# Attention and routed feed-forward in one block, the last group's steps reordered, and half-filled products joined

## The edit

- The second attention and the feed-forward after it are programs of one block. In place of the meeting, each engine waits for named counts of the attention (`attended`) before it writes into what that engine or another read there.
- In `extras`, the last group's transposes (`NX 3`) go from slot 1 to slot 2 and its router transposes (`RT 3`) to slot 3, behind which the logits (`RL 3`) come; the splits of the shared down weights (`SD`) go from slots 0 and 1 to slots 1 and 2, other splits and transposes later, some (`SX 6`, `SX 7`, `X 3`) among the expert tiles.
- The shared network's last 64 gate and 64 up columns lie side by side, and one product has both as its 128 columns of weights.
- The shared network's sixth down step and the second part of an expert's down step put the high part in rows from 0 and the low part in rows from 64 (`DUP`), with the weights there twice. One product has high x high and low x high together, so that two products stand where three did. An expert's 176 rows are taken as 128 and 48 in place of 88 and 88: five products where there were six. VectorE writes the 48 columns of an expert's product twice (`GE`) and subtracts in two operations (`HT`).
- The last group's second adding of rows (`CB 3 1`) goes behind its last down products; `E` of the first half waits for its half of them (`half_down`), and the last group is stored in two halves.

The diff, without changes of indentation, cut:

```diff
@@ flamingo
-                attention(nc, core, layer, w, a, gate_up, norm, norm_ffn, packed, router)
+                if layer == 0:
+                    with nc.Block() as block:
+                        attention(nc, core, block, layer, w, a, gate_up, norm, norm_ffn, packed, router)
+                else:
+                    block = ctx.enter_context(nc.Block())
+                    attended = attention(nc, core, block, layer, w, a, gate_up, norm, norm_ffn, packed, router)
+                    routed_feed_forward(nc, core, block, a, out, gate_up, router, home, attended)
...
@@ SharedFront.columns
-        return [slice(half * I_SH + i * P, half * I_SH + min((i + 1) * P, I_SH)) for half in range(2)]
+        return [slice(2 * FULL, 2 * I_SH)] if i == SLOTS - 1 else [slice(half * FULL + i * P, half * FULL + (i + 1) * P) for half in range(2)]
@@ routed_feed_forward
     extras = {
-        0: ["NB 3 0", "NB 3 1", "NB 3 2", "NB 3 3", "SD 0", "SD 1", "SC 2 0", "SC 2 1", "SC 2 2", "SC 2 3"],
-        1: ["NX 3 0", "NX 3 1", "SD 2", "SD 3", "SD 4", "SD 5", "SE 0"],
-        2: ["X 1 0", "X 1 1", "RT 3", "SE 1"],
-        3: ["RL 3", "SE 2"],
+        0: ["NB 3 0", "NB 3 1", "NB 3 2", "NB 3 3", "SC 2 0", "SC 2 1", "SC 2 2", "SC 2 3"],
+        1: ["X 1 0", "X 1 1", "SD 0", "SD 1", "SD 2"],
+        2: ["NX 3 0", "NX 3 1", "SD 3", "SD 4", "SD 5"],
+        3: ["RT 3", "SE 0", "SE 1", "RL 3"],
...
-        10: ["X 3 0", "X 3 1", "SE 7"],
-        11: ["SX 0", "SX 1", "SX 2"],
-        12: ["SX 3", "SX 4"],
-        13: ["SX 5", "SX 6", "SX 7"],
-        18: ["CB 0 0"], 19: ["CB 0 1", "CB 1 0"], 20: ["CB 1 1"], 21: ["CB 2 0", "CB 2 1"], 22: ["CB 3 0"], 23: ["CB 3 1"],
+        10: ["SE 6", "SE 7"],
+        11: ["SX 0"],
+        12: ["SX 1", "SX 2"],
+        13: ["SX 3", "SX 4"],
+        14: ["SX 5"],
+        18: ["CB 0 0"], 19: ["CB 0 1", "CB 1 0"], 20: ["CB 1 1"], 21: ["CB 2 0", "CB 2 1"], 22: ["CB 3 0"],
...
-        if i >= 2:
+        if s == 3:
+            out += steps("D 0 0", "D 0 1")
+        elif i >= 2 and s != 2:
             out += steps(f"D {m} {i - 2}")
...
+        order += steps(*(["SX 6"], ["SX 7"])[j]) if j < 2 else []
+        order += steps(f"X {LAST} {j - 8}") if j in (8, 9) else []
...
-    order += finish(LAST) + steps(f"E {LAST} 0", f"E {LAST} 1")
+    order += finish(LAST) + steps(f"CB {LAST} 1", f"E {LAST} 0", f"E {LAST} 1")
...
+        sp.wait_ge(*attended["weights_used"])
             sp.dma_start(ds_raw[:, 0:full, :], shared[0:full * P].rearrange("(t p) d -> p t d", p=P)).then_inc(sem("ds_loaded"), 16)
-            sp.dma_start(ds_raw[0:tail, full, :], shared[full * P:I_SH]).then_inc(sem("ds_loaded"), 16)
+        for lane in (0, DUP):
+            sp.dma_start(ds_raw[lane:lane + tail, full, :], shared[full * P:I_SH]).then_inc(sem("ds_loaded"), 16)
...
+        def store(first, batches):
+            sp.dma_start(out_dram[first:first + batches].rearrange("b s d -> s b d"), core.x[:, first:first + batches, :]).then_inc(sem("stored"), 16)
...
+        for half in range(2):
+            sp.wait_ge(sem("out_freed"), 2 * G - 1 + half)
+            store(LAST * GB + 2 * half, 2)
...
+                    if i < SLOTS - 1:
+                        last = three_pass(nc, out_of(b), [v[:, s % 3, toks] for v in hs], [v[:, i, :] for v in ds], i == 0 and b % 2 == 0, False)
+                    else:
+                        nc.tensor.matmul(out_of(b), hs[0][:, s % 3, toks], ds[0][:, i, :], start=False, stop=False)
+                        last = nc.tensor.matmul(out_of(b), hs[0][:, s % 3, toks], ds[1][:, i, :], start=False, stop=b % 2 == 1)
...
+                three_pass(nc, out, [v[:, j % 2, 0:P] for v in ht], [v[:, 0, own] for v in de_flat], True, False)
+                nc.tensor.matmul(out, ht[0][0:STACK, j % 2, P:2 * P], de_flat[0][0:STACK, 1, own], start=False, stop=False)
+                last = nc.tensor.matmul(out, ht[0][0:STACK, j % 2, P:2 * P], de_flat[1][0:STACK, 1, own], start=False, stop=True)
...
+                nc.vector.tensor_tensor(e_hid[:, j % 2, 0:I_MOE], e_act[:, j % 2, :], g_bank[j % 2][:, I_MOE:2 * I_MOE], ALU.mult)
+                nc.vector.tensor_tensor(e_hid[:, j % 2, P + DUP:P + STACK], e_act[:, j % 2, P:I_MOE], g_bank[j % 2][:, I_MOE + P:2 * I_MOE],
+                                        ALU.mult).then_inc(sem("e_hid_ready"), 1)
...
+                nc.vector.tensor_tensor(ht[1][:, j % 2, 0:P], u_bank[j % 2][:, 0:P], f32(ht[0][:, j % 2, 0:P]), ALU.subtract)
+                twin = ht[0][DUP:STACK, j % 2, P:2 * P]
+                nc.vector.tensor_tensor(twin, u_bank[j % 2][DUP:STACK, P:2 * P], f32(twin), ALU.subtract).then_inc(sem("ht_ready"), 1)
```

More of the change, by code:

```diff
@@ L50 @@
 I_SH, I_MOE, E = 704, 176, 8
+REST = I_SH % P
+FULL = I_SH - REST
 NF0 = 2048
@@ new lines, in _, with load @@
+        @block.sync
+        def _(sp):
+            def load(g):
+                src = ctx_dram[bass.ds(g * GB, GB)].rearrange("b s c -> s b c")
+                sp.dma_start(ctx_raw[:, :, :], src).then_inc(sem("ctx_loaded"), 16)
+            load(0)
+            if L == 1:
+                router.load(sp)
+            with sp.Fori(1, G) as g:
+                sp.wait_ge(sem("cn_ready"), g)
+                load(g)
+            sp.wait_ge(filled["Q"], 4 * G * NQ)
+            if L == 0:
+                packed.load(sp)
+            else:
+                gate_up.load(sp, a)
@@ new lines, in _, with step @@
+        @block.gpsimd
+        def _(pool):
+            def step(part, g, name, i, j):
+                m = round_of(name, g, j)
+                if name in ROUTE:
+                    router.gpsimd_step(pool, name, m, i, None)
+                elif name == "LNF":
+                    norm_after.root(pool, 0)
+                elif name in ("LNA", "LM"):
+                    norm.root(pool, m)
+                elif name == "Rp":
+                    pool.wait_ge(sem("rden_ready"), nth(4, m, i))
+                    scale = rden[:, i % 2, :].unsqueeze(2).to_broadcast([P, QH, P])
+                    nc.gpsimd.tensor_tensor(probs[:, i % 2, :, :], probs[:, i % 2, :, :], scale, ALU.mult).then_inc(sem("probs_scaled"), 1)
+                elif name == "KN":
+                    pool.wait_ge(sem("k_ss_ready"), m + 1)
+                    nc.gpsimd.tensor_tensor(k_r[:, :], k_ss[:, :], core.half[:, :], ALU.pow).then_inc(sem("k_r_ready"), 1)
+                    pool.wait_ge(sem("k_r_ready"), m + 1)
+                elif name == "KH":
+                    pool.wait_ge(sem("k_copied"), nth(4, m, i))
+                    keys = k_raw[:, i, :].rearrange("p (h d) -> p h d", d=P)
+                    scale = k_r[:, i * QH:(i + 1) * QH].unsqueeze(2).to_broadcast([P, QH, P])
+                    nc.gpsimd.tensor_tensor(keys, keys, scale, ALU.mult).then_inc(sem("kh_ready"), 1)
+                elif name == "Qp":
+                    pool.wait_ge(sem("q_ss_ready"), nth(4, m, i))
+                    nc.gpsimd.tensor_tensor(q_r[:, (j + 1) % 2, i, :], q_ss[:, i, :], core.half[:, 0:QH], ALU.pow).then_inc(sem("q_norm_ready"), 1)
+            step.engine = pool
+            walk(step)
@@ L1115, in weights_hi @@
         if i == 0:
-            act.wait_ge(self.loaded, 16 * 3)
+            act.wait_ge(self.loaded, 16 * 6)
         for cols in self.columns(i):
@@ L1404 @@
 SLOTS = 6
-EI = I_MOE // 2
+DUP = 64
+TAIL = I_MOE - P
+STACK = DUP + TAIL
 TOGETHER = 3
@@ new lines, in _ @@
+    @block.sync
+    def _(sp):
+        sp.wait_ge(*attended["weights_used"])
+        full, tail = divmod(I_SH, P)
+        shared = a["L1_ffn_Ws_down"]
+        sp.dma_start(ds_raw[:, 0:full, :], shared[0:full * P].rearrange("(t p) d -> p t d", p=P)).then_inc(sem("ds_loaded"), 16)
+        for lane in (0, DUP):
+            sp.dma_start(ds_raw[lane:lane + tail, full, :], shared[full * P:I_SH]).then_inc(sem("ds_loaded"), 16)
+        down = a["L1_ffn_We_down"].rearrange("e p d -> p e d")
+        sp.wait_ge(sem("up_filled"), 4)
+        sp.dma_start(de_raw[:, 0, :, :], down[0:P]).then_inc(sem("de_loaded"), 16)
+        for lane, rows in ((0, TAIL), (TAIL, DUP - TAIL), (DUP, TAIL)):
+            sp.dma_start(de_raw[lane:lane + rows, 1, :, :], down[P:P + rows]).then_inc(sem("de_loaded"), 16)
+        sp.wait_ge(sem("table_ready"), 1)
+        sp.wait_ge(sem("up_filled"), SLOTS)
+        sp.wait_ge(router.rows_sent, 16 * (2 * B + E))
+        for j in range(TILES):
+            if j % TOGETHER == 0:
+                _, rows = nc.values_load_multi_w_load_instructions(
+                    row_i[0:1, j:min(j + TOGETHER, TILES)], [mybir.EngineType.SP], min_val=0, max_val=E * REGION - P,
+                    skip_runtime_bounds_check_because="the table holds rows of the experts' regions")
+            row = rows[j % TOGETHER]
+            if j >= 3:
+                sp.wait_ge(filled["XT"], j - 2)
+                sp.wait_ge(sem("dest_ready"), j - 2)
```

(142 more changed lines are left out.)

1090 lines of the change are left out of this document (456 added, 634 removed), and 8 rows, old and new, of the table extras.

## What the kernel has to compute

```python
x = x + tanh(g_xattn[1]) * L1_xattn(layernorm(x), ctx_1024, mask, ...)     # 16 heads, 8 of keys
x = x + tanh(g_ffn[1]) * L1_ffn(layernorm(x), ...)

def L1_ffn(x):                                                             # 2048 tokens
    probs = softmax(x @ W_router.T)                                        # 8 experts
    rw, sel = top_k(probs, 2)
    combine = zeros.at[token, sel].add(rw)
    sh = silu_and_mul(x @ Ws_gate_up, 704) @ Ws_down
    shared_out = sh * sigmoid(x @ W_sgate.T)
    h = silu_and_mul(einsum('th,ehi->eti', x, We_gate_up), 176)
    eo = einsum('eti,eih->eth', h, We_down)
    return shared_out + einsum('eth,te->th', eo, combine)
```

## The kernel as it stood

| what | value |
|---|---|
| median of 3 runs | 1374.88 us (1372.93 to 1376.32) |
| profiled execution: own time, span | 1379.76 us, 1377.8 us |
| TensorE products busy | 1289.3 us, 94% of the span |
| VectorE, ScalarE, GpSimd busy | 888.4 us (64%), 776.2 us (56%), 436.3 us (32%) |
| granted TensorE clock, mean | 0.978 |

### Profiler output for the unedited kernel

How to read it: one execution, slowest core, us unless ns; L and a number is a source line. 1 busy time by engine, 2 the same in 40 slices (tenths; PEclk the granted TensorE clock), 3 DMA queues, 4 the chain that set the end, 5 groups by cost and what they waited for, 6 DMA issues and landing times. The chain is left out here.

```text
span 1377.8 us, 23715 instructions
## 1 busy us (share of the span) xinstructions
PE 1289.3 (94%) x8242; PEld 1139.5 (83%) x8242; DVE 888.4 (64%) x2436; ACT 776.2 (56%) x2113; POOL 436.3 (32%) x420
## 2 busy tenths in 40 slices
PE   3799999999999879999999988999999998899998
PEld 3588888888888768888888877998988987789986
DVE  4688888888887656643433345667676767585647
ACT  3587777777777623322222257666666665455542
POOL 1365556545654433100000002222241332053430
PEclk8999999999999979999999989999999999899999
DMA  7000000000000400300000020000000024123433
GB/s 251 9 1 1 9 1 0 0 8 0 0 0 1 98 0 1 123 1 0 0 0 1 9 69 9 1 9 1 9 29 4 13 83 115 43 73 102 124 113 136
DMA packets 42771, 49.91 MB, mean 36 GB/s; under 512 B 13711, under 2 KB 35160, under 8 KB 41912
## 3 DMA queue, kind: packets, MB, share of 16 engines
q1 hardware_dynamic: 38888, 38.33, 9.2%
q0 software_dynamic: 3792, 10.40, 2.0%
HBM read 36.23 MB, written 12.49 MB: 35 GB/s over the span
## 5 line engine op out<-in xcount | busy, mean ns | idle before, releaser
L955 POOL TENSOR_TENSOR probs_a<-probs_a,rden_a 128x512 f32<-128x512 f32 x128 | 133.4, 1042 | 337.1 <-DVE rden_a L914 335.4
L96 PE MATMUL bank<-wvo_hi,pc_hi_a 128*128 128x256 f32 x512 | 153.7, 300 | 1.9 <-DVE pc_lo_a L921 1.9
L1308 ACT ACTIVATE act_g_f<-bank 128x512 f32<-128x512 f32 x64 | 38.3, 599 | 189.1 <-PE bank L98 189.1
L97 PE MATMUL bank<-wvo_lo,pc_hi_a 128*128 128x256 f32 x512 | 143.9, 281 | 0.0
L98 PE MATMUL bank<-wvo_hi,pc_lo_a 128*128 128x256 f32 x512 | 143.9, 281 | 0.0
L826 ACT ACTIVATE pc_hi_a<-bank 128x512 fp32r<-128x512 f32 x128 | 76.6, 599 | 107.1 <-PE bank L98 105.0
L1365 DVE TENSOR_TENSOR hid_f<-act_g_f,bank 128x512 f32<-128x512 f32 x64 | 44.0, 687 | 143.3 <-ACT act_g_f L1308 143.3
L817 ACT ACTIVATE probs_a<-bank,nbias_a,q_r_a 128x128 f32<-128x128 f32 x256 | 114.5, 474 | 21.5 <-DVE nbias_a L908 21.5
L917 DVE TENSOR_TENSOR pt_lo_a<-bank,pt_hi_a 128x512 fp32r<-128x512 f32 x128 | 87.7, 686 | 58.8 <-ACT pt_hi_a L823 58.1
L921 DVE TENSOR_TENSOR pc_lo_a<-bank,pc_hi_a 128x512 fp32r<-128x512 f32 x128 | 88.0, 688 | 45.5 <-ACT pc_hi_a L826 45.5
L96 PE MATMUL bank<-xt_hi_f,w_gu_hi_f 128*128 128x512 f32 (+1 forms) x256 | 101.9, 398 | 0.0
(11 more groups left out here) (292 smaller groups left out, 4017.5 us busy)
## 6 DMA issues: line engine op xcount, KB each, us to landing
xs_raw_f<-rows_in SPq DMA_DIRECT2D x39, 129.0 KB
q_raw_p<-in_L_xattn_Wq SPq DMA_DIRECT2D x4, 1024.0 KB, 8.8
y_tok_f<-rows_out SPq DMA_DIRECT2D x4, 1024.0 KB, 8.9
we_raw<-in_L_ffn_We_gate_up SPq DMA_DIRECT2D x2, 1408.0 KB, 12.0
o_raw_p<-in_L_xattn_Wo SPq DMA_DIRECT2D x1, 2048.0 KB, 10.3
x_sb<-in_x SPq DMA_DIRECT2D x4, 512.0 KB, 13.8
ctx_raw_a<-in_ctx SPq DMA_DIRECT2D x8, 256.0 KB, 2.8
o_early<-in_L_xattn_Wo SPq DMA_DIRECT2D x1, 2048.0 KB, 15.4
```

The costliest lines, as they stand in the source:

```text
L96: nc.tensor.matmul(out, w[0], x[0], start=start, stop=False)
L97: nc.tensor.matmul(out, w[0], x[1], start=False, stop=False)
L955: nc.gpsimd.tensor_tensor(probs[:, i % 2, :, :], probs[:, i % 2, :, :], scale, ALU.mult).then_inc(sem("probs_scaled"), 1)
```

## Forecast, written ahead of the run

The prediction took TensorE as nearly always busy (84.68 of 85 us over the expert tiles). Gaps 7.5, clock 2, products 9 and end 2 us sum to 20.5, taken as 18: 1357 us, range 1349 to 1366.

## On the chip

Change in run time: -1.2%.

The changed kernel takes 1358.78 us (median of 5 runs, 1354.66 to 1359.76) where the kernel before took 1375.03 us (5 runs beside it): 16.3 us less, ratio 0.9875 with the 95% interval 0.9858 to 0.9893.

What follows compares the result with a forecast made beforehand.

Steps and rivals of the forecast that it cites:

- The two gaps: TensorE's standstills at the barrier (3.2 us) and for the last group's transposed tokens (4.3 us): both counted as closed, 7.5 us.
- the low clock: Clock of 0.79 over 12 us behind the two standstills of TensorE: perhaps 2 us given back.
- The forecast's reason: Last group's tokens come late as ScalarE waits for down weights loaded after the barrier; without it, load starts about 3 us earlier.
- The shared network's products: Joined gate and up columns save 24 x 0.23 = 5.5 us, the last down slot 16 x 0.12 = 1.9 us.
- lost ahead of the tiles: Up to the expert tiles the path runs through the router's scatters: about 3 us of the products' saving lost, 9 us remain.
- The experts' down products: One of six products saved in each of 39 expert tiles: 39 x 0.12 = 4.7 us.
- The strongest counter-argument: VectorE gets two more operations a tile; a tile stretched by 0.6 us would add 23 us, giving 1380 us; slower: chance 0.04.
- The end: At the kernel's end, 1.58 us of combining leaves the chain and half a store comes earlier: 2 us.

## Review

### Why the prediction was right, and which of its terms were not

The main cause of the 16.3 us is that TensorE, which sets the pace over most of the feed-forward (busy 59.5 of 60 us in the expert tiles), has less to do: with the shared network's products put apart again the kernel took 1365.5 us, 6.7 us more than the changed kernel's 1358.8, and with six products a tile again 1361.7 us, 2.9 us more. The other cause is the meeting of the engines and the order of the steps together: with both put back it took 1365.0 us, 6.2 us more. These three add to 15.8 of 16.3 us; that they fit so closely is partly chance, as each is known to some 2 us. The old end of the kernel, put back alone, shows 0 by its median and 1.8 us in the trace. The forecast of 1357 us had the direction, and the time lies 1.8 us over it, inside the range of 1349 to 1366. Its sum of 20.5 us, cut to 18, was too large by its terms as follows.

- The two gaps (the meeting, and the wait for the last group's transposed tokens at the logits) and the low clock, counted as 7.5 + 2 us: mis-sized, 6.2 us measured. I read them as costs of every execution. But with the old meeting and the old order and all else changed, TensorE waited 1.4 us for the tokens where the trace before has 4.3. In that trace ScalarE stood 2.5 us for something the profile cannot name, and the execution took 1379.76 us against the median of 1374.88. Both times stood in the table before, and I did not take the difference off. The forecast's reason, that the late down weights hold ScalarE, names only a part of it: with both put back ScalarE still waited 2.3 us for them, and the wait at the logits was 1.4 us. The load of the experts' down weights, suspected in the place, is not it: issued at once, it left the wait at 1.4 us. The 2 us for the low clock were read from a stretch that ended before the clock rose again; in the trace before it cost about 4 us (16 logit products 3.6 us against 1.7 in the changed kernel, the next 12 products 5.1 against 2.9), with both put back about 2. That the term comes near what a common execution loses is luck.
- The two gaps as two savings: wrong in kind. The meeting's 3.2 us gave VectorE time to normalise the last group's tokens, which the old order transposes in its second slot. With the old order and no meeting, TensorE waited 2.0 us for those tokens and 1.0 us for their low part, and the time was 1363.8 us, near the 1365.0 us with the meeting. Only the later order lets the removal count.
- The shared network's products, 7.4 us, from which, with the experts', I took some 3 us off as lost ahead of the tiles: the 7.4 were right and the loss did not show. With the products apart, the time ahead of the tiles grew by 4.1 us and the wait for the first tile's rows stayed (5.0 us against 5.1). The rows come through GpSimd's scatters. Of the 4.1 us, 2.3 come through the slots that lie ahead of the first scatter; some 1.5 come from the scatters themselves, which took that much longer in this one trace, for a reason that no run shows. So the reason for the loss was sound in part, and that nothing was lost may be chance.
- The experts' down products, 39 x 0.12 = 4.7 us: too large, 2.9 us by the medians and 1.9 us in the expert tiles alone. The strongest counter-argument, VectorE's two added operations a tile, explains part: with one of the two left out the tiles took 1.2 us less. What the other costs is not shown. The argument did not come true as the new limit: TensorE is busy 59.5 of 60 us there.
- The end, 2 us: about right in size, wrong in its path. With the old end the stretch from the last expert tile on is 1.8 us longer, though the median, 1358.7 us, shows no difference. The 1.58 us of adding, which were to leave the chain, are still in it (1.68 us); what left it are TensorE's last products, 1.2 us, which now run beside the adding.

Two of the errors went against each other, and that the forecast came within 1.8 us is in part luck: a loss of 3 us that did not show covered for gaps and products counted too high.

What was missed is the new wait. TensorE stands 5.1 us for the first tile's rows, since its own work ahead of them now ends 61.4 us after the first slot's start and not 76.7 (12 products went behind the wait), while the last scatter starts at 60.0 us and not 71.1, and the granted clock is 0.83 over the 10 us about it, near 0.50 in the 3.5 us behind the wait. With one more slot ahead of the tiles, and the first tile's transposes, the last splits and transposes placed about that wait, the kernel took 1354.7 us, faster than the changed kernel by 4.1 us.

### What to carry to other kernels

Count a matrix product by its columns and not by how full its rows or weights are: join half-filled ones where TensorE sets the pace, and check by one more run what the engine that prepares the joined operands has left. A barrier's standstill is worth its length only if it did not hide the next wait behind it, so take it away together with the order behind it. Before a wait in a trace is counted, hold that execution's own time against the median, and after a gain look for the wait that is now the longest and fill it with work that needs nothing of it.

### What the runs showed of the hardware

A product with half its rows or half its weight columns costs what a full one does. Rows of the kernel before, products by shape (weights' rows x columns, moving rows x columns, count, busy us, mean ns):

```profile
L98 PE MATMUL bank<-xt_hi,ws_lo 128*128 128x512 f32 x80 | 32.2, 402 | 0.0
...
L97 PE MATMUL bank<-ds_lo_f,hs_hi_f 128*128 128x256 f32 x80 | 22.6, 283 | 0.0
...
L98 PE MATMUL bank<-xt_hi,ws_lo 128*64 128x512 f32 x16 | 6.3, 393 | 0.0
...
L97 PE MATMUL bank<-ds_lo_f,hs_hi_f 64*128 64x256 f32 x16 | 4.4, 278 | 0.0
```

A product of 64 rows takes 278 ns where one of 128 takes 283, and one of 64 weight columns 393 ns where one of 128 takes 402. The Trainium skill, on its page "TensorE: Matmul & The Clock Gate", section "Back-to-back issue gap", gives the spacing of isolated products by the columns alone, 262 cycles for 256 columns (an estimate from it is 109 ns at 2.4 GHz); the chain before adds 0.12 us for one, and the trace agrees to about a tenth.

Not expected: the lower of the clock's two levels, 1.2 and 2.4 GHz, followed most standstills, but not by their length. Behind the 5.1 us wait of the changed kernel twelve products ran 0.21 us apart and not 0.12, at 0.50; with that wait filled the stretch about it is at 1.00. Behind the 4.3 us wait of the kernel before the clock was 0.50 for 10 us. With the meeting and the old order put back, a wait of 1.4 us was followed by 0.57 over 4 us:

```profile
1176.00:1180.00 4.00, 4.00 (x14) 3.21 (x14) 0.00 (x0) 0.00 (x0) 0.00 (x0) 0.57 0.00 0
```

The meeting's own 3.2 us were followed by 1.00 in that kernel and in the kernel before, and by 0.57 over 4 us with the meeting put back alone. What decides between them these runs do not show.
